# q, k and v projections as products of fp32r halves, and rows of ones by DMA, in the front of an attention and expert layer

## The edit

The four memsets of `ks` on POOL are replaced by eight DMAs from a tile of ones. The weights wq, wk and wv are split once into fp32r halves (`wh` by ACT, `wl` by DVE), ahead of the steps. In each step ACT copies `ht` to `hth` (fp32r) and POOL subtracts it from `ht` to give `htl`, and TensorE makes three fp32r products for each fp32 product before, after waiting for `htl_ready`. `ht` has one buffer, which waits for `htl_ready`. The gates' rows are worked out one after the other, in half the space.

```diff
...
             xhat = [early.sb(f"xhat{u}", [P, NB, D], F32) for u in range(2)]
-            ht = [early.sb(f"ht{u}", [P, KC, BLK], F32) for u in range(2)]
+            ht = early.sb("ht", [P, KC, BLK], F32)
+            htl = [early.sb(f"htl{u}", [P, KC, BLK], F32R) for u in range(2)]
+            hth = [early.sb(f"hth{u}", [P, KC, BLK], F32R) for u in range(2)]
+            wh = {n: early.sb(f"{n}h", [P, KC, D], F32R) for n in ("wq", "wk", "wv")}
+            wl = {n: early.sb(f"{n}l", [P, KC, D], F32R) for n in ("wq", "wk", "wv")}
             PARTS = [("q", 0), ("q", 1), ("k", 0), ("k", 1)]
...
                 load(0, u)
+            for g in range(NG):
+                for row in range(2):
+                    r = PRODUCTS * DH + row
+                    sp.dma_start(ks[g][r:r + 1].rearrange("a h (k q) -> a (h k) q", q=P), keep["ones"][0:HPG * KT, :]).then_inc(ones_ready, 16)
             steps(step)
...
                 if back:
-                    pe.wait_ge(s["ht_ready"], j)
+                    pe.wait_ge(htl_ready, j)
                 if front:
...
                             pe.wait_ge(s["rest_ready"], 4 * (j - 1) + n - 1)
+                        cols = slice(half * P, (half + 1) * P)
                         for kc in range(KC):
-                            ins = nc.tensor.matmul(ps[:, QK + n % 2, :], keep["w" + qk][:, kc, half * P:(half + 1) * P],
-                                                   ht[1 - u][:, kc], start=kc == 0, stop=kc == KC - 1)
+                            nc.tensor.matmul(ps[:, QK + n % 2, :], wh["w" + qk][:, kc, cols], hth[1 - u][:, kc], start=kc == 0, stop=False)
+                            nc.tensor.matmul(ps[:, QK + n % 2, :], wh["w" + qk][:, kc, cols], htl[1 - u][:, kc], start=False, stop=False)
+                            ins = nc.tensor.matmul(ps[:, QK + n % 2, :], wl["w" + qk][:, kc, cols], hth[1 - u][:, kc],
+                                                   start=False, stop=kc == KC - 1)
                         ins.then_inc(s["qk_done"], 1)
...
                             pe.wait_ge(s["v_ready"], 4 * (j - 1) + n - 1)
+                        k = slice(n * P, (n + 1) * P)
                         for kc in range(KC):
-                            ins = nc.tensor.matmul(ps[:, V + n % 2, 0:D], ht[1 - u][:, kc, n * P:(n + 1) * P], keep["wv"][:, kc],
-                                                   start=kc == 0, stop=kc == KC - 1)
+                            nc.tensor.matmul(ps[:, V + n % 2, 0:D], hth[1 - u][:, kc, k], wh["wv"][:, kc], start=kc == 0, stop=False)
+                            nc.tensor.matmul(ps[:, V + n % 2, 0:D], hth[1 - u][:, kc, k], wl["wv"][:, kc], start=False, stop=False)
+                            ins = nc.tensor.matmul(ps[:, V + n % 2, 0:D], htl[1 - u][:, kc, k], wh["wv"][:, kc],
+                                                   start=False, stop=kc == KC - 1)
                         ins.then_inc(s["v_done"], 1)
...
             ins.then_inc(s["rows_done"], 1)
+            pe.wait_ge(wl_ready, 3)
             steps(step)
...
                 pe.sem_inc(pv_done[v], FREE)
-            pe.wait_ge(ones_ready, NG)
-            pe.wait_ge(s["ht_ready"], 2 * B)
+            pe.wait_ge(ones_ready, 16 * 2 * NG)
+            pe.wait_ge(htl_ready, 2 * B)
             pe.wait_ge(s["rest_ready"], 4 * 2 * B)
...
                     act.wait_ge(s["shift_ready"], b + 1)
+                    if j:
+                        act.wait_ge(htl_ready, j)
                     if not early:
...
                     for kc in range(KC):
-                        ins = nc.scalar.activation(ht[u][:, kc], ps[:, XT + kc, :], ACT.Identity,
+                        ins = nc.scalar.activation(ht[:, kc], ps[:, XT + kc, :], ACT.Identity,
                                                    scale=shift[:, CA, kc:kc + 1], bias=shift[:, SA, kc:kc + 1])
                     ins.then_inc(s["ht_ready"], 1)
+                def split_ht():
+
+                    act.wait_ge(s["ht_ready"], j + 1)
+                    nc.scalar.activation(hth[u][:], ht[:], ACT.Copy).then_inc(hth_ready, 1)
+
                 if back:
...
                     take_high(1)
+                if front:
+                    split_ht()
                 if back:
...
             deviation(0)
+            for n in ("wq", "wk", "wv"):
+                nc.scalar.activation(wh[n][:], keep[n][:], ACT.Copy).then_inc(wh_ready, 1)
             steps(step)
...
                 j = 2 * b + u
+                if front:
+                    pl.wait_ge(hth_ready, j + 1)
+                    nc.gpsimd.tensor_tensor(htl[u][:], ht[:], hth[u][:].bitcast(F32), ALU.subtract).then_inc(htl_ready, 1)
                 if back:
...
             pl.wait_ge(vs_ready, NG)
-            for g in range(NG):
-                nc.gpsimd.memset(ks[g][PRODUCTS * DH:ROWS], 1.0).then_inc(ones_ready, 1)
-            pl.wait_ge(ones_ready, NG)
             steps(step)
...
             normalise(0, 0, True)
+            for n, name in enumerate(("wq", "wk", "wv")):
+                dve.wait_ge(wh_ready, n + 1)
+                nc.vector.tensor_tensor(wl[name][:], keep[name][:], wh[name][:].bitcast(F32), ALU.subtract).then_inc(wl_ready, 1)
             dve.wait_ge(s["rows_done"], 1)
...
```

More of the change, by code:

```diff
@@ L294, in front @@
             rows = early.sb("rows", [B, 4, D], F32)
-            sign, size = early.sb("sign", [B, 2, D], F32), early.sb("size", [B, 2, D], F32)
+            sign, size = early.sb("sign", [B, D], F32), early.sb("size", [B, D], F32)
         prob = [pool.sb(f"prob{w}", [P, HPG, 2 * BANK], F32) for w in range(2)]
@@ L311, in front @@
         pv_done, o_used, o_stored = pool.sems("pv_done"), pool.sem("o_used"), pool.sems("o_stored")
+        hth_ready, htl_ready = pool.sem("hth_ready"), pool.sem("htl_ready")
+        wh_ready, wl_ready = pool.sem("wh_ready"), pool.sem("wl_ready")
         ones_ready, vs_ready = pool.sem("ones_ready"), pool.sem("vs_ready")
@@ L773, in gate_rows @@
                 nc.vector.tensor_scalar(rows[:, CB - GA], rows[:, CB - GA], 1.0, None, ALU.add)
[L774 to L778, removed]
+                for gate in (GA - GA, GB - GA):
+                    g = rows[:, gate, :]
+                    nc.vector.tensor_scalar(sign[:], g, 0.0, 2.0, ALU.is_ge, ALU.mult)
+                    then(nc.vector.scalar_tensor_tensor(size[:], g, -1.0, g, ALU.mult, ALU.max))
+                    then(nc.vector.tensor_scalar(size[:], size[:], 0.25, None, ALU.max))
+                    ins = nc.vector.scalar_tensor_tensor(g, sign[:], -1.0, size[:], ALU.add, ALU.mult)
+                    if gate == 0:
+                        then(ins)
+                ins.then_inc(s["rows_ready"], 1)
             def step(b, u, front, back, early, last):
@@ L1505, in program @@
         with ExitStack() as attention:
-            shapes = {"wq": ([P, KC, D], F32), "wk": ([P, KC, D], F32), "wv": ([P, KC, D], F32), "mask": ([P, BLK], F32),
+            shapes = {"mask": ([P, BLK], F32),
                       "v": ([P, B, KT, D], F32),
@@ L1510, in program @@
             first.update(keep)
-            modulation(nc, first, dram)
+            with ExitStack() as raw:
+                first.update({n: raw.enter_context(nc.sbuf_tensor(n, [P, KC, D], F32)) for n in ("wq", "wk", "wv")})
+                modulation(nc, first, dram)
             front(nc, first, dram)
```

## The program it belongs to

```python
h = _layernorm(x, axis=-1) * (1 + ca) + sa
x = x + ga * _L0_attn_ref(h, wq, wk, wv, wo)   # q = h @ wq.T, k = h @ wk.T, v = h @ wv.T; 16 heads, causal softmax
h = _layernorm(x, axis=-1) * (1 + cb) + sb
x = x + gb * _L0_ffn_ref(h, norm_scale, w_router, w_up, w_down)   # top 2 of 8 experts
```

## The kernel as it stood

| | before |
|---|---|
| median of three runs | 1189.42 us (1188.88 to 1189.63) |
| profiled execution | 1189.06 us, span 1187.3 us |
| PE, DVE, ACT, POOL busy, share of the span | 86%, 68%, 46%, 39% |
| mean granted TensorE clock | 0.919 of full |
| granted clock, 20 to 30, 31 to 40, 40 to 52 us, 60 to 160 us | 0.76, 0.50, 0.90, 1.00 |
| the steps j = 0 to 8 | from about 31 to about 157 us |
| POOL subtraction of the low parts (L671), 128x512, 32 times | 1191 ns each |
| ACT `ht` (L602), two of 128x512 per step, start of each step's pair | 34.6, 38.5, 55.8, 67.5, 80.3, 93.1, 112.1, 127.3 us |

### Its profile

One profiled execution on the slowest core, in us unless ns is written; L12 is line 12 of the kernel. 1 busy time (PEld: TensorE's weight loads), 2 busy tenths in 40 slices (PEclk: granted clock), 3 DMA queues, 4 the chain that ended last, 5 costly groups with the idle time before them and its releaser, 6 DMA issues. The chain is left out here.

```text
span 1187.3 us, 20617 instructions
## 1 busy us (share of the span) xinstructions
PE 1018.1 (86%) x6026; PEld 599.8 (51%) x6027; DVE 802.3 (68%) x2467; ACT 541.7 (46%) x866; POOL 468.5 (39%) x583
## 2 busy tenths in 40 slices
PE   3798999999999999999936867622999999999995
PEld 1454433333333333333203656512888888888884
DVE  3767788888888888888314978777555555555553
ACT  1454466666666666666730222253333333333331
POOL 5232332222222222222221487770455555555553
PEclk9799999999999999999977666556999999999998
DMA  3377295444444444440035666530444444444443
GB/s 124 108 209 176 94 155 74 64 65 65 65 64 64 64 65 64 64 65 14 12 84 190 231 217 233 208 129 14 76 81 81 81 81 80 80 80 81 79 81 52
DMA packets 84182, 116.15 MB, mean 98 GB/s; under 512 B 13225, under 2 KB 60462, under 8 KB 82962
## 3 DMA queue, kind: packets, MB, share of 16 engines
q1 hardware_dynamic: 67410, 88.23, 32.2%
q0 software_dynamic: 16704, 27.08, 12.5%
HBM read 74.40 MB, written 40.60 MB: 97 GB/s over the span
## 5 line engine op out<-in xcount | busy, mean ns | idle before, releaser
L562 ACT ACTIVATE att_prob<-att_ps 128x384 f32<-128x384 f32 (+2 forms) x384 | 298.7, 813 | 136.1 <-PE att_ps L488 131.7
L419 PE MATMUL att_ps<-att_ks,att_qs 96*128 96x512 bf16 (+3 forms) x768 | 242.7, 331 | 16.1 <-DVE att_negmax L696 12.3
L694 DVE CUSTOM_DVE_ANT_0 att_masked<-att_ps,mask 128x128 bf16<-128x128 f32 (+3 forms) x512 | 234.8, 484 | 21.8 <-PE att_ps L419 20.8
L648 POOL TENSOR_SCALAR_AFFINE_SELECT att_prob<-att_prob 128x256 f32<-128x256 f32 x256 | 103.9, 406 | 338.6 <-ACT att_prob L562 336.9
L488 PE MATMUL att_ps<-att_qs,att_ks 98*128 98x512 bf16 (+3 forms) x768 | 234.0, 328 | 1.7 <-ACT att_prob L562 1.3
L696 DVE TENSOR_REDUCE att_negmax<-att_ps 128x1 f32<-128x512 f32 x256 | 176.1, 688 | 41.9 <-PE att_ps L419 40.5
L419 PEld LDWEIGHTS att_ps<-att_ks,att_qs 96*128 96x128 bf16 x768 | 74.4, 97 | 224.9 <-issue 63.8
L465 PE MATMUL att_ps<-att_prob,att_vs 128*32 128x512 f32 (+3 forms) x1536 | 163.4, 497 | 1.9 <-POOL att_prob L648 0.8
L1427 POOL DMA_INDIRECT exp_gb<-batch_gates,exp_batch x71 | 69.6, 980 | 168.8 <-DVE exp_y L1444 97.9
L1418 POOL DMA_INDIRECT out<-exp_y,exp_token x71 | 112.9, 1590 | 29.3 <-issue 19.9
L1338 PE MATMUL exp_ps<-wuh,exp_xth 128*128 x284 | 119.2, 420 | 1.1 <-DVE exp_xtl L1449 1.1
(11 more groups left out here) (167 smaller groups left out, 1544.3 us busy)
## 6 DMA issues: line engine op xcount, KB each, us to landing
att_qs<-q_parts SPq DMA_DIRECT2D x96, 128.0 KB, 4.7
att_ks<-k_parts SPq DMA_DIRECT2D x96, 128.0 KB, 7.1
exp_x<-x_by_expert SPq DMA_DIRECT2D x71, 129.0 KB, 2.0
wu<-in_wu SPq DMA_DIRECT2D x8, 1024.0 KB, 7.3
q_parts<-prj_parts SPq DMA_DIRECT2D x16, 384.0 KB, 2.5
k_parts<-prj_parts SPq DMA_DIRECT2D x16, 384.0 KB, 2.8
prj_x<-in_x SPq DMA_DIRECT2D x8, 512.0 KB, 4.9
o_heads<-att_out_sb SPq DMA_DIRECT2D x128, 32.0 KB
```

What stands on the lines that cost most here:

```text
L419: return nc.tensor.matmul(ps[:, bank, 0:n], qs[g][0:PRODUCTS * DH, head, qt * P:(qt + 1) * P], ks[g][0:PRODUCTS * DH, head, k0:k0 + n], st ...
L562: nc.scalar.activation(prob[s % 2][:, head, 0:n], ps[:, ST + 2 * (c % 2):ST + 2 * (c % 2) + 2, :].rearrange("p a n -> p (a n)")[:, 0:n], A ...
L648: nc.gpsimd.affine_select(out=both, in_=both, pattern=[[0, 2], [1, P]], compare_op=ALU.is_ge, fill=0.0, base=0, channel_multiplier=-1).the ...
L694: return nc.vector.tensor_tensor_reduce(masked[v][:, 0:n], ps[:, bank, 0:n], keep["mask"][:, BLK - n:], -1.0, -MASKED, ALU.add, ALU.min, out)
```

## Measured

Slower: a run takes 0.74% more time than it did.

The kernel became slower: 1197.88 us (1197.03 to 1198.11) against 1189.15 us, a ratio of 1.0074 with a 95% interval of 1.0057 to 1.0092; both times are medians of four executions. The profiled execution has a span of 1196.0 us against 1187.3.

What follows compares the result with a forecast made beforehand. Up to about 157 us it took the first normalisation, then TensorE's steps, then TensorE and DVE with the maxima as bounds. Head 6 plus steps 8 made 14 us off 1189.4: 1175 us, 8 times in 10 between 1165 and 1184.

Steps and rivals of the forecast that it cites:

- The head: Kernel start up to the second step: ones by DMA bring the first normalised input 7 to 8 us earlier, about 6 us left.
- 2 us of splits: In the head: three weight splits on DVE, which the transposes wait for, cost about 2 us.
- 3.5 us of a new wait: Before the first projections: ACT's copy and POOL's subtraction of the new input, about 3.5 us with nothing to overlap.
- The steps: Seven steps, repeating every 12.83 us before: each gains 1 to 1.3 us, about 8 us in all.
- the 2 us a step of cheaper products: In each step: three fp32r products at 0.70 us replace one fp32 at about 0.86 to 0.9, saving TensorE some 2 us.
- POOL's 2.4 us: In each step: POOL gains a subtraction of about 2.4 us between the input and the next step.
- The 2.87 us of a later step: Time of four DVE normalisations in a later step, set against 7.36 us for the same four in the head.
- The products themselves: In the steps: three fp32r products of 512 columns cost 0.70 us, one fp32 product about 0.86 to 0.9 us.
- The clock: In the head: TensorE will still run part of it at the low clock; no size of its own.
- The other side: In the steps: copy, subtraction and delayed remainders set steps over 15 us, kernel about 1198 us; slower had chance 0.04.

## Review

### Why the prediction was wrong

The forecast was 1175 us, faster; measured were 1197.88 against 1189.15 us, slower by 0.74%.

**The main cause.** The input's new subtraction on GpSimd (POOL in the profile; 128x1024, 2.34 to 2.5 us) falls beside VectorE's normalisation of the next block, which can't get on while it runs: four normalisations took 1.38 us with POOL idle, 2.87 in the kernel before beside two short POOL instructions, and 5.14 after the change. The step's chain runs through that normalisation (normalisation, last two remainders, ACT's mid parts, ACT's v, TensorE's last two v blocks), so TensorE then waited 3.7 to 4.3 us in each of the steps 1 to 4. Two experiments show it. With the subtraction cut to 16 of its 1024 columns and all else as changed, the kernel took 1182.0 us; with the normalisation alone moved ahead of the remainders, where POOL has nothing to do, 1176.2 us, with steps of 10.8 and 11.6 us in place of 16.3 and 16.7. VectorE's remainders, which read PSUM, took 0.69 us whatever POOL did (0.69 us each in the kernel with the normalisation moved, before POOL's subtraction and inside it).

The Trainium skill ("SBUF — State Buffer", section "Who interferes with whom") says that VectorE in its two-port modes, which `tensor_scalar` can enter, and GpSimd exclude each other for the whole of an instruction: "Whoever issues first gets the shared pair for the whole instruction; the other **fully blocks** (not throttle)." The trace agrees: the second of four normalisations ended at 92.88 us, just after POOL's subtraction, which ran from 90.24 to 92.73, and the third and fourth each 0.15 us after one of POOL's next two instructions. Whether VectorE was in a two-port mode there no run shows; only the hold-up is seen.

**The head: right in kind, too large in what was left of it.** The forecast had the first normalised input 7 to 8 us earlier by taking the memsets from POOL, with 2 us of splits and 3.5 us of a new wait against it, and 6 us left at step 2. Those terms leave 1.5 to 2.5 us; the rest of the 6 was left to the shorter products of the first step, which got no figure there and some 2 us in a later step. The first transposes did start 6.9 us earlier (24.39 for 31.26 us), and the ones by DMA alone brought the kernel to 1180.7 us, 8.2 us under the one before. But the wait for copy and subtraction before the first projections and the longer step 1 left 1.6 us at step 2, whose `ht` started at 54.19 us for 55.81. Part of that is the main cause again: with the normalisation moved it started at 51.77.

**The steps: the step that failed.** The forecast took the steps for TensorE-bound, counted the 2 us a step of cheaper products, less some for ACT, as 8 us in all, and put nothing of its own into the sum for POOL's 2.4 us. It had seen that POOL's memsets stretched the normalisation in the head, and didn't carry that over to a subtraction on POOL in the steps. The 2.87 us of a later step, with which it compared the 7.36 of the head, were held up too: with POOL idle the four take 1.38. Nor were the steps bound by TensorE alone: in the kernel before, TensorE already waited 1.37 us in steps 3 and 4 for ACT's v at the end of the same chain. Steps 2 to 5 became 2.9 to 3.8 us longer than before instead of 1 to 1.3 shorter.

**The products themselves.** Three fp32r products are cheaper than one in fp32, as forecast: in the trace after they start 0.23 us apart at the higher clock, 0.70 for three, against 0.86 for one of fp32. Yet even with the normalisation out of the way that can't be seen in the whole: 1176.2 us with split products, 1177.5 with fp32 products in the same order and with the same DMAs, a difference that can't be told from zero. The split starts step 2 about 7 us later, and the steps win that back.

**The clock.** The forecast expected the low clock in the head alone. After TensorE's idle stretch of 4.3 us in each middle step the rest of the step was granted 0.50, which is 1.2 GHz, and took 1.8 us longer. With products that nobody reads put into that stretch in steps 1 to 4, the normalisation still took 5.17 us, the clock stayed at 1.00 and a step took 14.1 us instead of 16.3: a second cost of about 2 us a step, caused by the first. In the whole kernel, 1195.5 us, its removal can't be told from zero. The Trainium skill ("TensorE: Matmul & The Clock Gate", section "HAM oscillation — how this bites in real kernels") tells of a loop in which each wait puts TensorE back to the lower level; the trace agrees, with 0.50 from 97.4 to 102.1 us.

**The other side.** The forecast named the chain of copy, subtraction and delayed remainders on ACT, POOL and DVE, with steps over 15 us and an end at about 1198 us, as the strongest way to be wrong, and gave slower a chance of 0.04. Steps and end came out so, but an end within 0.2 us is luck in part: the low clock's 2 us a step were not in that account. The remainders were late because the normalisation ahead of them on VectorE was, not because of the subtraction's own latency: with that latency still there and the normalisation moved, the steps were 10.8 and 11.6 us.

### What to carry to other kernels

Before giving GpSimd a long elementwise instruction, look at what VectorE does in SBUF at that time, and whether the step's chain runs through it: compare the same VectorE rows beside an idle and a busy GpSimd (here 1.38 and 5.14 us for four). A TensorE that is nine tenths busy can still be waiting at the end of another chain; follow its last idle time back before counting cheaper products as gain. Moving one VectorE operation into GpSimd's idle time was worth 21.7 us here with the split products (1197.9 to 1176.2 us); with fp32 products and the ones by DMA it was 3.2 us (1180.7 to 1177.5), not clear of the noise.

### What was not expected of the hardware

The hold-up goes by the length of GpSimd's single instruction: beside a 0.31 us and two 1.2 us subtractions four normalisations took 3.19 us, beside a 2.49 us one and the same two 5.14 us. TensorE was granted 0.50, which is 1.2 GHz, for the 4.7 us after it had been idle for 4.29 us, and 1.00 in the kernel before after 1.37 us.
